# One kernel, its 125-row transfers on the sync queue made in two pieces

## The edit

Each of these transfers becomes two, one of partitions 0 to 111 and one of partitions 112 to 124, issued one after the other on the same queue. Each adds 16 to the semaphore, so the waits count twice as much. The data moved and the order of work stay as they are. It touches 25 issues for each stored table (two in `project`, five in `renew`), 25 for each of four sets of kept rows, 25 each for layer 3's x out and back, 25 for the output, and the one for x at the start. Edge, weight and expert loads are left as they are.

```diff
+PA = 112
...
-                    v.wait_ge(s_stored[b], 4 * (t - b) if not isinstance(t, int) else 16 * (t // 4))
+                    v.wait_ge(s_stored[b], 8 * (t - b) if not isinstance(t, int) else 32 * (t // 4))
...
-                    sp.dma_start(to, rows_out).then_inc(s_stored[b], 16)
+                    sp.dma_start(to[0:PA], rows_out[0:PA]).then_inc(s_stored[b], 16)
+                    sp.dma_start(to[PA:P], rows_out[PA:P]).then_inc(s_stored[b], 16)
...
-                    sp.dma_start(back[:, t % 4, :], part["back"][P * t:P * t + P, :]).then_inc(s_back[t % 4], 16)
+                    sp.dma_start(back[0:PA, t % 4, :], part["back"][P * t:P * t + PA, :]).then_inc(s_back[t % 4], 16)
+                    sp.dma_start(back[PA:P, t % 4, :], part["back"][P * t + PA:P * t + P, :]).then_inc(s_back[t % 4], 16)
...
-                    sp.dma_start(out[P * t:P * t + P, :], x[:, t, :]).then_inc(s_out, 16)
+                    sp.dma_start(out[P * t:P * t + PA, :], x[0:PA, t, :]).then_inc(s_out, 16)
+                    sp.dma_start(out[P * t + PA:P * t + P, :], x[PA:P, t, :]).then_inc(s_out, 16)
...
-                    sp.dma_start(keep[0][P * t:P * t + P, :], xn[:, t, :]).then_inc(keep[1], 16)
+                    sp.dma_start(keep[0][P * t:P * t + PA, :], xn[0:PA, t, :]).then_inc(keep[1], 16)
+                    sp.dma_start(keep[0][P * t + PA:P * t + P, :], xn[PA:P, t, :]).then_inc(keep[1], 16)
...
-                    sp.dma_start(table[P * t:P * t + P, :], rows[:, t % 4, :] if passing else dst[:, t, 0:table.shape[1]]).then_inc(s_store[t % 4], 16)
+                    made = rows[:, t % 4, :] if passing else dst[:, t, 0:table.shape[1]]
+                    sp.dma_start(table[P * t:P * t + PA, :], made[0:PA]).then_inc(s_store[t % 4], 16)
+                    sp.dma_start(table[P * t + PA:P * t + P, :], made[PA:P]).then_inc(s_store[t % 4], 16)
...
-                sp.dma_start(x[:, :, :], nodes(ins["x"])).then_inc(s_first, 16)
+                sp.dma_start(x[0:PA, :, :], nodes(ins["x"])[0:PA, :, :]).then_inc(s_first, 16)
+                sp.dma_start(x[PA:P, :, :], nodes(ins["x"])[PA:P, :, :]).then_inc(s_first, 16)
```

More of the change, by code:

```diff
@@ L1242, in store @@
                         rows_out, to = dst[:, bass.ds(t, 1), 0:table.shape[1]].rearrange("p o c -> p (o c)"), table[bass.ds(t * P, P), :]
-                    sp.dma_start(to, rows_out).then_inc(s_stored[b], 16)
+                    sp.dma_start(to[0:PA], rows_out[0:PA]).then_inc(s_stored[b], 16)
+                    sp.dma_start(to[PA:P], rows_out[PA:P]).then_inc(s_stored[b], 16)
                 each(sp, NT, store, 4)
                 for b in range(4):
-                    sp.wait_ge(s_stored[b], 16 * ((NT - b + 3) // 4))
+                    sp.wait_ge(s_stored[b], 32 * ((NT - b + 3) // 4))
 def weights(core, ph, name, M, *srcs):
@@ L1740, in _ @@
                         sp.wait_ge(s_half, t + 1)
-                    sp.dma_start(table[P * t:P * t + P, :], rows[:, t % 4, :] if passing else dst[:, t, 0:table.shape[1]]).then_inc(s_store[t % 4], 16)
+                    made = rows[:, t % 4, :] if passing else dst[:, t, 0:table.shape[1]]
+                    sp.dma_start(table[P * t:P * t + PA, :], made[0:PA]).then_inc(s_store[t % 4], 16)
+                    sp.dma_start(table[P * t + PA:P * t + P, :], made[PA:P]).then_inc(s_store[t % 4], 16)
             if table is not None:
                 for b in range(4):
-                    sp.wait_ge(s_store[b], 16 * ((NT - b + 3) // 4))
+                    sp.wait_ge(s_store[b], 32 * ((NT - b + 3) // 4))
             if out is not None:
-                sp.wait_ge(s_out, 16 * NT)
+                sp.wait_ge(s_out, 32 * NT)
         if fetch:
@@ L1828, in _ @@
                     if t >= 4:
-                        act.wait_ge(s_store[t % 4], 16 * (t // 4))
+                        act.wait_ge(s_store[t % 4], 32 * (t // 4))
                     act.copy(rows[:, t % 4, 512:passing], out1[:, t % B1, 1, 0:passing - 512]).then_inc(s_half, 1)
@@ L1912, in _ @@
                         if back is not None:
-                            v.wait_ge(s_back[t % 4], 16 * (t // 4 + 1))
+                            v.wait_ge(s_back[t % 4], 32 * (t // 4 + 1))
                             v.drain()
@@ L1945, in _ @@
                         if t >= 4:
-                            v.wait_ge(s_store[t % 4], 16 * (t // 4))
+                            v.wait_ge(s_store[t % 4], 32 * (t // 4))
                         v.tensor_copy(rows[:, t % 4, 0:min(passing, 512)], out1[:, t % B1, 0, 0:min(passing, 512)])
@@ L2213, in gather @@
                                           ).then_inc(s_x[b], 16)
-                gp.wait_ge(s_tx, 16 * NT)
+                gp.wait_ge(s_tx, 32 * NT)
                 for t in range(TT):
@@ L2328, in _ @@
                         v.tensor_reduce(w[i][:, :, D + 4 * k:D + 4 * k + 4], tmp[:, i, k, :, :].rearrange("p k (h c) -> p k h c", h=4), AX.X, ALU.add)
-                v.wait_ge(s_first, 16)
+                v.wait_ge(s_first, 32)
                 v.drain()
```

## The computation

```python
x, src, dst, edge_attr_128, edge_type_2 = inputs   # x (3125, 256), the edge lists 50000
# layer 0: two GAT convolutions    layer 1: sums over edges    layer 2: edge features and attention
# layer 3: two HGT layers; after each layer's convolution a mix, then a mixture of experts
h = (x @ W).reshape(n, HEADS, HID)                  # a projection of every node
msg = h[src] * alpha[:, :, None]                    # rows gathered by the source of each edge
out = jax.ops.segment_sum(msg, dst, num_segments=n) # and summed at its destination
...
x = x + (v - mean(v)) / sqrt(var(v) + eps)          # the norms between the parts
```

## Where the time went without the edit

| | us |
|---|---|
| median of 3 runs | 7957.1 |
| lowest, highest | 7951.61, 7958.37 |
| span of the profiled execution | 7949.6 |
| PE busy | 5184.5 (65%) |
| DVE (VectorE) busy | 4994.5 (63%) |
| POOL (GpSimd) busy | 3662.9 (46%) |
| SyncE's DMA queue q1, time of its packets | 19.3% of 16 engines' span |
| mean granted TensorE clock | 0.847 |

### One profiled run, no edit

How to read it: one execution, slowest core, us unless ns; L and a number is a source line. 1 busy time by engine, 2 the same in 40 slices (tenths; PEclk the granted TensorE clock), 3 DMA queues, 4 the chain that set the end, 5 groups by cost and what they waited for, 6 DMA issues and landing times. The chain is left out here.

```text
span 7949.6 us, 108271 instructions
## 1 busy us (share of the span) xinstructions
PE 5184.5 (65%) x21657; PEld 3647.6 (46%) x21658; DVE 4994.5 (63%) x12038; ACT 2383.1 (30%) x5922; POOL 3662.9 (46%) x3784
## 2 busy tenths in 40 slices
PE   4554277747765676675946665776777777776764
PEld 3554144434443654454923344663444444444443
DVE  6787477767776346644166565237999639996453
ACT  0000155325521220001213212223777227772321
POOL 1888277437730146772137720133666116662014
PEclk9999977777787898786956677899999899998787
DMA  1332444324430662334823421774667236772026
GB/s 68 125 126 94 66 125 128 79 67 126 125 61 19 220 214 82 88 90 125 303 62 107 107 45 31 245 229 159 208 209 211 59 108 212 211 211 81 23 92 201
DMA packets 567529, 1020.86 MB, mean 128 GB/s; under 512 B 188186, under 2 KB 328414, under 8 KB 558568
## 3 DMA queue, kind: packets, MB, share of 16 engines
q0 software_dynamic: 191616, 489.64, 22.9%
q1 hardware_dynamic: 345129, 495.90, 19.3%
q10 hardware_dynamic: 30528, 32.52, 1.2%
HBM read 926.84 MB, written 90.26 MB: 128 GB/s over the span
## 5 line engine op out<-in xcount | busy, mean ns | idle before, releaser
L677 POOL DMA_INDIRECT l_hgt_ep_g<-l_tkm,l_hgt_ep_ix x832 | 922.6, 1109 | 445.5 <-PE l_hgt_ep_out L762 241.7
L677 POOL DMA_INDIRECT l_gat_ep_g<-l_gat_th,l_gat_ep_ix x832 | 835.6, 1004 | 240.1 <-issue 230.3
L762 PE MATMUL l_gat_ep_out<-l_gat_ep_g,l_gat_ep_here 128*126 128x264 f32 x1664 | 702.4, 566 | 151.9 <-DVE l_gat_acc L911 142.9
L470 POOL DMA_INDIRECT recs<-place_stage,place_pos x400 | 520.5, 1301 | 143.6 <-issue 135.9
L762 PEld LDWEIGHTS l_gat_ep_out<-l_gat_ep_g,l_gat_ep_here 128*126 128x126 f32 x1664 | 386.9, 263 | 376.7 <-DVE l_gat_acc L911 300.2
L2261 DVE TENSOR_TENSOR f_moe_experts_yb<-f_moe_experts_py,f_moe_experts_b2s 128x256 f32<-128x256 f32 x208 | 88.4, 425 | 718.4 <-PE f_moe_experts_py L2244 703.0
L2212 POOL DMA_INDIRECT f_moe_experts_xg<-f_moe_tx,f_moe_tok x208 | 196.5, 945 | 738.5 <-PE f_moe_experts_px L2225 622.0
L762 PE MATMUL l_hgt_ep_out<-l_hgt_ep_g,l_hgt_ep_here 128*126 128x288 f32 x1664 | 500.5, 424 | 53.0 <-DVE l_hgt_ep_g L897 51.7
L2432 POOL DMA_INDIRECT l_edges_g<-l_table,l_edges_ix x416 | 417.4, 1003 | 180.2 <-issue 100.7
L2235 PE MATMUL f_moe_experts_phid<-f_moe_experts_xt,f_moe_experts_w1b 128*128 128x128 f32 x3392 | 430.7, 282 | 73.4 <-DMA f_moe_experts_b1b<-in_L_ffn_b 62.9
L801 ACT COPY l_gat_ep_stage<-l_gat_ep_out 30x264 f32<-30x264 f32 x832 | 308.0, 371 | 555.8 <-PE l_gat_ep_out L762 543.2
(11 more groups left out here) (592 smaller groups left out, 11696.2 us busy)
## 6 DMA issues: line engine op xcount, KB each, us to landing
l_hgt_ep_hot<-locrow SPq DMA_DIRECT2D x208, 256.0 KB, 4.8
f_moe_experts_w1b<-in_L_ffn_w SPq DMA_DIRECT2D x32, 1024.0 KB
f_moe_experts_w2b<-in_L_ffn_w SPq DMA_DIRECT2D x32, 1024.0 KB
f_moe_experts_w1b<-in_L_ffn_w SPq DMA_DIRECT2D x64, 512.0 KB
f_moe_experts_w2b<-in_L_ffn_w SPq DMA_DIRECT2D x64, 512.0 KB
f_moe_experts_w1b<-in_L_ffn_W SPq DMA_DIRECT2D x56, 512.0 KB
f_moe_experts_w2b<-in_L_ffn_W SPq DMA_DIRECT2D x56, 512.0 KB
l_gat_ep_hot<-locrow SPq DMA_DIRECT2D x104, 256.0 KB
```

The source lines that it names most:

```text
L470: gp.indirect_dma_start(recs, bass.IndirectOffsetOnAxis(ap=pos[:, b, j:j + 1].bitcast(U32), axis=0), stage[:, b, j, :], None).then_inc(sca ...
L677: gp.indirect_dma_start(g[:, b % NB, j, 0:W], None, table, bass.IndirectOffsetOnAxis(ap=ix[:, b, j:j + 1].bitcast(U32), axis=0)).then_inc( ...
L762: pe.matmul(out[:, t % 4, 0:WO], here[:, b % 2, t, :], g[:, b, t, F:F + WO], start=True, stop=True).then_inc(s_out, 1)
```

## Measured

The kernel needs nearly the same time, 0.37% less.

| | before | after |
|---|---|---|
| median, us | 7957.1 (5 runs, 7950.32 to 7966.74) | 7929.24 (5 runs, 7922.1 to 7941.38) |
| ratio | | 0.9963, 95% interval 0.995 to 0.9975 |
| span of the profiled execution | 7949.6 | 7921.6 |
| PE busy | 5184.5 | 5181.4 |
| VectorE busy | 4994.5 | 4995.1 |

The engines are as busy as before; what went is waiting, about 28 us of it. The profiles show where. The start first: the timeline of SyncE's issues and VectorE's first work after the change, which answers to the earlier trace rows.

The account below looks back on a forecast made before the run. Most of the kernel was taken as bound by PE, DVE and GpSimd phases the change does not enter. 15 + 5 + 2.5 + 2 + 2 + 3 - 2.4, about 27 us off, gave 7930 us, range 7912 to 7948.

Parts of the forecast that it names:

- The start: Load of x at kernel start: at 288 instead of 121 GB/s, about 15 us come off the path.
- The main cause: Transfers of 125 rows: dealt over 5 of 16 DMA engines; 112 rows can use 16, and 13 rows 13.
- The ends of phases: Waits behind last stores: 5 and 2.5 us off layer 3's tables, 2 a GAT table, 2 other ends together.
- Within phases: Stores of layer 3's first table and x share engines with experts' gathers; freeing them may give 3 us.
- The second issue: Extra SyncE issue, 0.3 us a tile: hidden except at about eight phase ends, costing 2.4 us back.

## Looking back

### Why the predicted total was right, and which of its terms were not

The forecast was 7930 us, about 27 us off; measured were 7929.24, off 0.37% (0.25 to 0.5). The mechanism was right, but that the total came within 1 us is luck: forecast less what the traces show, the start fell short by 5 us, the ends gave 12 more, and 6 were missing elsewhere, as told below; and the interval of the measured gain, 20 to 40 us, is itself 20 us wide. The main cause was named in it: a transfer of 125 rows runs on 5 of the 16 DMA engines, because it is dealt out evenly over a number of engines that divides its rows, and 112 rows run on 16. Three measurements show it. Single loads of 112, 115 and 113 rows kept 1.09, 0.34 and 0.07 of the engines busy and took 13.6, 26.6 and 121.8 us. The whole change with the cut after row 115, so that the large piece stays on 5 engines, took 0.9997 of the time of before (0.9987 to 1.0006), against 0.9963 with the cut after 112 (its start was even 4.7 us later than before, its ends a little shorter). And each of three parts made alone gained: the load of x 12.7 us, the stores of layer 3's two wide tables (4 KB rows) 10.3, all the other stores and loads 10.3.

The Trainium skill, page DMA: Bandwidth & Descriptors, section "Why a DMA increments its semaphore by 16 and not by 1", states that rule (the largest count up to 16 that divides the slowest dimension of both sides); the traces agree with it: shares of 0.34 for 125 and 115 rows, 0.07 for 113, 0.68 for 100. The same page's "Rules for kernel authors" advise against two transfers to disjoint partition halves. The cut after row 115 agrees, with no gain; the cut after 112 does not, and the measurement decides: there the large piece kept 1.09 of the engines busy where the whole kept 0.34.

The terms of the sum were less good than the sum, as far as one trace of each kernel tells:

- The start, forecast 15 us off for the quicker load of x: the term was too large. VectorE's first work came 10.85 us earlier and the next phase 9.96. The load of x itself was nearly as quick as forecast (priced at 288 GB/s, measured at 247 to 268). What failed was to take the six small loads behind it as unchanged: they got slower. The second of them was issued 16.1 us earlier than before (10.09 against 26.16), the last only 13.6 earlier (16.62 against 30.20), and it had landed only 10.85 earlier (26.2 against 37.1): 2.5 us went in their issues, 1.3 to 2.9 us each where they had been 0.9 to 1.0, and 2.7 in the last one's transfer. Why is not settled; with the cut after row 115 they were slow as well.
- The ends of phases, forecast 5 + 2.5 + 2 + 2 us off and 2.4 back, 9.1 net: the term was too small. By how much earlier the work behind each end starts they gave 10.1 and 3.2 behind the wide tables and 2.8, 1.9, 1.2, 1.4 and 0.7 behind the others, 21.3 in all. The largest miss is the first wide table. The sum counted one wait of 9.1 us; a second, of 3.8, belonged to the same end, and both together fell to 2.2. The backlog of several 512 KB stores on 5 engines went as a whole, not just the last store's longer transfer. This end is also the least steady one: over five profiles with these stores in one piece it took 12.2 to 22.3 us from the last matmul to the next phase, and 6.6 with them in two.
- Within phases, forecast 3 us off for freeing engines that the experts' gathers share: this step failed. The first wide table's matmuls ran 11.24 us ahead from the first tile to the last; nothing was gained inside. VectorE was busy 51.7 of 60 us there before and 51.9 of 60 after, so its work, then PE's, set the pace, not the stores. A second profile of the kernel before shows that this need not hold at the phase's end: there VectorE's copies of the last four tiles waited 17.5 us in all for row buffers that stores still held, where they had waited 13.6 for PE, and the last store was issued 5.4 us after the last matmul began instead of 1.5.
- The second issue, held to be hidden but at phase ends: not so behind the second GAT table. There SyncE issued one transfer every 1.15 us before the change, at the pace at which tiles were made; now its two issues, with their register work, take 1.14 us a tile and 0.5 to 0.9 more at every fourth, where the loop turns: 1.27 on average (30.5 us for 24 tiles). These are the last table issues of that phase, after the change:

```profile
1692.61 0.43 DVE L1227 COPY l_g<-l_gat_h_out 125x264 f32<-125x264 f32 x1 [0.49 <-PE l_gat_h_out L1189]
...
1695.95 0.33 SPq L1244 DMA_DIRECT2D l_gat_th<-l_g  x1
1696.52 0.32 SPq L1245 DMA_DIRECT2D l_gat_th<-l_g  x1
1697.13 0.35 SPq L1244 DMA_DIRECT2D l_gat_th<-l_g  x1
1697.53 0.38 SPq L1245 DMA_DIRECT2D l_gat_th<-l_g  x1
```

  The last tile is ready at 1693.04 and its second piece is issued at 1697.53, 4.5 us later; before the change the last tile was issued 0.05 us after it was ready. So the wait behind the last issue fell by 6.4 us, from 8.6 to 2.2, and only 1.9 reached the path.

What stays open: why the unchanged first wide table ends with 10.7 us from its last store to the next phase in some profiles and 15 to 17 in others (the 5 engines moved 125 GB/s over the phase's last 18 us in one of 10.7 and 117 in one of 15.2, but why is not known), why the small loads at the start got slower, and the 3.3 us lost in stages without any changed transfer, which profiles of one kernel differ by as well. The scatter stage gave 638.4 to 644.6 us in eight profiles, and not in step with any part of the change. Whether the order of small loads at the start could keep more of its gain wasn't tried.

### What to carry to other kernels

Look at the DMA share while a single large transfer is all that moves: a share near 5/16 with nothing else in the way says that the row count picks few engines. Cut where the large piece has a multiple of 16 rows: here the cut at 112 gained and the one at 115 did not, and 113 rows took 9 times as long to load as 112. Expect little where little waits: this kernel, with all such transfers cut, gained 0.37%. Look for the gain where something waits for the last transfer, at the start, at barriers and at the output, and add up every wait of that end; inside the phase, bound by VectorE and PE here, it was worth nothing, unless the backlog reached the row buffers. Where tiles come faster than the queue's engine can issue two transfers, the second issue takes part of it back.

### What the runs showed of the hardware that was not expected

- Engines at work don't move data at one rate. Loads of 25 pieces of 1 KB a row came at 24 GB/s on 1 engine, 119 to 121 on 5, but 145 on 10, 178 on 15 (120 rows), 265 on 16 (112 rows), and 31 on 2. So 120 rows took 19.5 us, longer than 112 rows and 13 rows together, 17.2. Stores of 4 KB rows show none of it: 3.1, 3.3 and 3.6 us for 112, 120 and 100 rows.
- The load of 13 rows, 325 KB, took 5.4 us by itself, where about 1 us and a 2 us delay had been expected; in the pair it cost 3.6.
- Small loads behind an x in two pieces were slower than behind one piece, at both cuts that were tried. After row 112 their issues took up to 2.94 us each, after row 115 up to 3.04, as against 0.9 to 1.0 with no cut, and the last one landed 9.6 and 9.2 us after its issue, as against 6.9. With the cut after 115, where x came at the same 121 GB/s as uncut, the start was therefore worse than with no cut: VectorE at 41.94 against 37.19 us.
